# Late K and Q copied whole and split by GpSimd in the attention slots, and a new order of the work behind attention

### What is the reference?

```python
q = heads(layernorm(x) @ W_q); k, v = heads(ctx @ W_kv)        # 16 heads of 16
x = x + tanh(g_xattn) * (softmax(q @ k.T * 16 ** -0.5) @ v @ W_proj + b_proj)
h = layernorm(x)                                               # 2048 rows
top, e = top_k(h @ gate_w.T, 2); w = softmax(top)
ffn(h, up, down) = (silu(h @ up_gate.T) * (h @ up_value.T)) @ down.T
x = x + tanh(g_ffn) * (ffn(h, shared) + sum_k w[k] * ffn(h, expert e[k]))
```

### What does the change do?

K and Q of batches 2 and 3 are copied whole from PSUM by ScalarE into free parts of the tile of transposed rows, and GpSimd splits each of the four in one slot, 1 to 4, after which it is stored. The residuals of these four leave VectorE, which has only maxima there. Stores and loads of batches 0 and 1 have another order with separate semaphores for K and V, and TensorE's order ahead of slot 0 is another. Behind attention, layer norm rows, transposes, projection, first shared block and router have a new order. The router takes the gate weights, widened with zeros to 32 columns, as the stationary operand, and its result is transposed back. The routing arithmetic on VectorE is interleaved with the shared blocks in another order.

```diff
+WHOLE_ORDER = [(1, 2), (1, 3), (0, 2), (0, 3)]
+SPLIT_ORDER = [(1, 2), (0, 2), (1, 3), (0, 3)]
...
+        def whole(a, b):
+            n = WHOLE_ORDER.index((a, b))
+            return xnT[:, :, n * T:(n + 1) * T]
...
             send_k(0)
             send_v(0)
-            sp.wait_ge(kv_out[0], 16 * KV_OUTS)
+            send_q(0)
+            sp.wait_ge(k_out[0], 16 * QK_OUTS)
             for g in range(2):
                 load_rows(0, g, 1, k_unit, K_RUNS)
-            send_q(0)
-            sp.wait_ge(q_out[0], 16 * Q_OUTS)
+            sp.wait_ge(q_out[0], 16 * QK_OUTS)
             for g in range(2):
                 load_rows(0, g, 0, q_unit, Q_RUNS)
+            send_v(1)
+            sp.wait_ge(v_out[0], 16)
             for g in range(2):
                 load_v(0, g)
             for g in range(2, NG):
-                load_rows(0, g, 1, k_unit, K_RUNS)
-                load_rows(0, g, 0, q_unit, Q_RUNS)
-                load_v(0, g)
+                load_unit(0, g)
+            send_k(1)
+            send_q(1)
+            send_v(2)
+            send_max(0, 0)
+            send_v(3)
             for b in range(1, B):
-                send_k(b)
-                send_v(b)
-                send_q(b)
-                if b == 2:
-                    send_max(0, 0)
-            for b in range(1, B):
-                sp.wait_ge(kv_out[b], 16 * KV_OUTS)
-                sp.wait_ge(q_out[b], 16 * Q_OUTS)
-            with sp.Fori(0, B - 1) as b:
                 for g in range(NG):
-                    send_max(b * NG + g + 1, (g + 1) % NG)
-                    sp.wait_ge(pv_done, (b * NG + g) * TB + TB)
-                    load_unit(b + 1, g)
+                    u = (b - 1) * NG + g
+                    send_max(u + 1, (g + 1) % NG)
+                    if 1 <= u <= len(SPLIT_ORDER):
+                        a, late = SPLIT_ORDER[u - 1]
+                        send_parts(a, late, k_out[late] if a else q_out[late])
+                    if g == 0:
+                        sp.wait_ge(k_out[b], 16 * QK_OUTS)
+                        sp.wait_ge(q_out[b], 16 * QK_OUTS)
+                        sp.wait_ge(v_out[b], 16)
+                    sp.wait_ge(pv_done, u * TB + TB)
+                    load_unit(b, g)
...
+            def split_whole(n):
+                a, b = SPLIT_ORDER[n]
+                pool.wait_ge(whole_sb, WHOLE_ORDER.index((a, b)) + 1)
+                nc.gpsimd.tensor_copy(parts[:, b, a, 0, :, :], whole(a, b)).then_inc(split_step, 1)
+                pool.wait_ge(split_step, 3 * n + 1)
+                nc.gpsimd.tensor_tensor(whole(a, b), whole(a, b), parts[:, b, a, 0, :, :], ALU.subtract
+                                        ).then_inc(split_step, 1)
+                pool.wait_ge(split_step, 3 * n + 2)
+                nc.gpsimd.tensor_copy(parts[:, b, a, 1, :, :], whole(a, b)).then_inc(split_step, 1)
+                pool.wait_ge(split_step, 3 * n + 3)
+                nc.gpsimd.tensor_tensor(parts[:, b, a, 2, :, :], whole(a, b), parts[:, b, a, 1, :, :], ALU.subtract
+                                        ).then_inc(split_done, 1)
...
+                if 1 <= u <= len(SPLIT_ORDER):
+                    split_whole(u - 1)
...
+            def whole_k(b):
+                act.wait_ge(k_ps, b + 1)
+                nc.scalar.copy(whole(1, b), bank(K_BANK, 2)).then_inc(whole_sb, 1)
+
+            def whole_q(b):
+                act.wait_ge(q_ps, b + 1)
+                nc.scalar.mul(whole(0, b), bank(Q_BANK[b], 2), float(HD) ** -0.5).then_inc(whole_sb, 1)
+
             std_of(0, 1)
-            for b in range(B):
+            for b in range(2):
                 high_k(b)
-                if b == B - 1:
-                    copy_first_max()
                 copy_xnT(b)
                 mid_part(1, b)
                 copy_v(b)
-                if b + 1 < B:
-                    std_of(b + 1, b + 2)
-                    apply_rows(b + 1)
+                std_of(b + 1, b + 2)
+                apply_rows(b + 1)
                 high_q(b)
+                if b == 1:
+                    std_of(3, 4)
                 mid_part(0, b)
+            whole_k(2)
+            copy_xnT(2)
+            copy_v(2)
+            apply_rows(3)
             act.wait_ge(gates_in, 16 * 2)
             nc.scalar.activation(tanh_g[:, :], gates[:, :], ACT.Tanh).then_inc(tanh_done, 1)
+            whole_k(3)
+            whole_q(2)
+            copy_xnT(3)
+            copy_first_max()
+            copy_v(3)
+            whole_q(3)
...
+            std_of(0, B + 1)
+            std_of(1, B + 2)
             copy_out(UNITS - 1, (UNITS - 1) % 2)
...
-            std_of(0, B + 1)
-            std_of(1, B + 2)
-            for t in range(NT - TB, NT):
-                act.wait_ge(atT_ps, t + 1)
-                nc.scalar.copy(attnT[:, t % TB, :, :], turned(t).rearrange("p (c n) -> p c n", c=DC)).then_inc(atT_sb, 1)
+            for q in range(2):
+                act.wait_ge(atT_ps, NT - TB + 2 * q + 2)
+                nc.scalar.copy(attnT[:, 2 * q:2 * q + 2, :, :], bank(6 + q).rearrange("p (t c n) -> p t c n", t=2, c=DC)
+                               ).then_inc(atT_sb, 2)
+            copy_rowsT(0)
             std_of(2, B + 3)
-            copy_rowsT(0)
             copy_rowsT(1)
             std_of(3, B + 4)
             copy_rowsT(2)
             copy_rowsT(3)
+            act.wait_ge(logitT_ps, 1)
+            nc.scalar.copy(logitsT, bank(LOGIT_T_BANK)).then_inc(logitT_sb, 1)
...
             dve.wait_ge(const_step, 3)
-            max_pair(0, 0, 0)
-            max_pair(0, 1, 0)
-            resid_part(1, 2)
-            ln_shift(3)
-            max_pair(0, 2, 0)
-            max_pair(0, 3, 0)
-            max_pair(0, 4, 0)
-            max_pair(0, 5, 0)
-            resid_part(0, 2)
-            max_pair(0, 6, 0)
-            max_pair(0, 7, 0)
-            resid_part(1, 3)
-            for p in range(5):
-                max_pair(1, p, 1)
-            resid_part(0, 3)
-            max_pair(1, 5, 1)
-            max_pair(1, 6, 1)
-            max_pair(1, 7, 1)
+            for w in range(2):
+                for p in range(8):
+                    max_pair(w, p, w)
...
+            ln_apply(0, B + 1)
             normalise(UNITS - 1, B - 1, NG - 1)
             residual(NT - TB)
             stats2(2)
-            ln_apply(0, B + 1)
             ln_apply(1, B + 2)
-            for t in range(NT - TB + 1, NT + 1):
-                residual(t)
+            for t in range(NT - TB, NT, 2):
+                dve.wait_ge(proj_ps, t + 2)
+                nc.vector.scalar_tensor_tensor(x_sb[:, t:t + 2, :], bank((5, 2)[t % TB // 2]).rearrange(
+                    "p (t d) -> p t d", t=2), tanh_g[:, 0:1], x_sb[:, t:t + 2, :], ALU.mult, ALU.add).then_inc(x1_done, 2)
             stats2(3)
...
             project_k(2, 0)
+            project_k(2, 1)
             first_pair(0, 0)
-            project_k(2, 1)
+            project_v(2, (0, 1))
             first_pair(0, 1)
-            project_v(2, 0)
+            turn_xn(2)
             first_pair(0, 2)
-            turn_xn(2)
+            project_v(2, (2, 3))
             first_pair(0, 3)
-            project_v(2, 1)
+            project_k(3, 0)
             first_pair(0, 4)
+            project_k(3, 1)
+            first_pair(0, 5)
             project_q(2, 0)
-            first_pair(0, 5)
+            first_pair(0, 6)
             project_q(2, 1)
-            first_pair(0, 6)
-            project_k(3, 0)
             first_pair(0, 7)
-            project_k(3, 1)
+            turn_xn(3)
             turn_max(0, 0)
-            project_v(3, 0)
-            first_pair(1, 0)
-            turn_xn(3)
-            first_pair(1, 1)
-            project_v(3, 1)
-            first_pair(1, 2)
-            project_q(3, 0)
-            first_pair(1, 3)
+            for p in range(TB):
+                project_v(3, (p,))
+                first_pair(1, p)
             first_pair(1, 4)
-            project_q(3, 1)
+            project_q(3, 0, (0,))
             first_pair(1, 5)
+            project_q(3, 0, (1,))
+            project_q(3, 1, (0,))
             first_pair(1, 6)
+            project_q(3, 1, (1,))
             first_pair(1, 7)
             pe.wait_ge(ones_rows, 1)
             pe.wait_ge(rowsT_sb, B)
-            pe.wait_ge(resid_done, 2 * B)
+            pe.wait_ge(whole_sb, len(WHOLE_ORDER))
             slot(0, 0, 0, first=True)
...
             def router(b):
-                pe.wait_ge(rowsT_sb, B + b + 1)
-                for t in range(b * TB, (b + 1) * TB):
-                    for c in range(DC):
-                        last = mm(bank(7)[:, t * E:(t + 1) * E], xnT[:, c, t * P:(t + 1) * P], gate_sb[:, c, :],
-                                  c == 0, c == DC - 1)
+                pe.wait_ge(rowsT_sb, B + max(b, 1) + 1)
+                for c in range(DC):
+                    for t in range(TB):
+                        tok = b * T + t * P
```

(161 more changed lines are left out.)

38 lines of the change are left out of this document (14 added, 24 removed).

### What did one profiled run look like?

One profiled execution on the slowest core, in us unless ns is written; L12 is line 12 of the kernel. 1 busy time (PEld: TensorE's weight loads), 2 busy tenths in 40 slices (PEclk: granted clock), 3 DMA queues, 4 the chain that ended last, 5 costly groups with the idle time before them and its releaser, 6 DMA issues.

```text
span 549.7 us, 8931 instructions
## 1 busy us (share of the span) xinstructions
PE 518.2 (94%) x2968; PEld 326.6 (59%) x2968; DVE 300.8 (55%) x546; ACT 276.1 (50%) x441; POOL 155.3 (28%) x181
## 2 busy tenths in 40 slices
PE   8967979999999999999989999999999999999992
PEld 7624522333333333334448647669999999999992
DVE  3655676787888787875447487223233333323331
ACT  1734446777777777776553210212444445444430
POOL 4301422332221111111000000201565566566643
PEclk9988989999999999999998699999999999999997
DMA  7879663773556477500004001102334334443432
GB/s 261 283 216 304 208 189 110 183 192 91 163 163 163 122 202 197 120 4 3 19 2 151 3 0 39 45 33 86 59 60 67 67 60 64 64 66 58 68 49 29
DMA packets 44880, 58.59 MB, mean 107 GB/s; under 512 B 6352, under 2 KB 36688, under 8 KB 44336
## 3 DMA queue, kind: packets, MB, share of 16 engines
q1 hardware_dynamic: 29536, 36.12, 23.9%
q0 software_dynamic: 7488, 10.23, 11.9%
q10 hardware_dynamic: 7824, 11.81, 6.4%
HBM read 37.89 MB, written 20.05 MB: 105 GB/s over the span
## 4 chain that ended last, share of the span: by engine, by line
PE 80%; DMA 6%; DVE 5%; ACT 2%; issue 2%; SPq 2%; ACTq 1%; POOLq 0%; POOL 0%
PE ps L1049 64%; PE ps L1135 11%; DMA out<-unit_region 2%; DMA x_sb<-in_x 2%; PE ps L1143 2%; PE ps L1402 1%; DVE neg_max L764 1%; DVE rows L733 1%; ACT ctx_region L626 1%; DMA v_rows<-dn_region 1%; SPq L343 1%; DVE stats L721 1%; DVE dn_region L758 1%; SPq L327 1%; DMA qk_parts<-up_region 1%
## 5 line engine op out<-in xcount | busy, mean ns | idle before, releaser
L764 DVE TENSOR_REDUCE neg_max<-ps 128x2 f32<-128x1024 f32 x128 | 150.9, 1219 | 44.0 <-PE ps L1049 43.9
L626 ACT ACTIVATE ctx_region<-ps 128x512 f32<-128x512 f32 x256 | 140.1, 596 | 59.8 <-PE ps L1049 59.3
L1049 PE MATMUL ps<-unit_region 96*128 96x512 bf16 (+1 forms) x512 | 136.1, 387 | 13.4 <-DVE neg_max L764 6.0
L1049 PE MATMUL ps<-unit_region,ctx_region 128*128 128x128 f32 (+1 forms) x968 | 113.8, 274 | 0.0
L1049 PEld LDWEIGHTS ps<-unit_region 96*128 96x128 bf16 (+1 forms) x512 | 48.1, 99 | 108.8 <-ACT ctx_region L626 59.0
L1049 PEld LDWEIGHTS ps<-unit_region,ctx_region 128*128 128x128 f32 (+1 forms) x968 | 110.5, 189 | 0.6 <-issue 0.6
L1049 PE MATMUL ps<-dn_region,unit_region 128*128 (+1 forms) x330 | 78.2, 379 | 0.0
L532 POOL DMA_INDIRECT out<-unit_region x39 | 61.9, 1586 | 55.6 <-DMA out<-unit_region 52.4
L505 POOL DMA_INDIRECT unit_region<-x_rows,unit_region x39 | 38.7, 991 | 128.8 <-DVE unit_region L1003 86.9
L687 ACT COPY ctx_region<-up_region 128x1536 f32 x39 | 57.3, 1472 | 34.7 <-PE ps L1049 32.7
L1135 PE MATMUL ps<-ctx_region,unit_region 128*32 128x512 f32 x512 | 69.1, 611 | 1.6 <-ACT ctx_region L626 0.7
(11 more groups left out here) (141 smaller groups left out, 422.3 us busy)
## 6 DMA issues: line engine op xcount, KB each, us to landing
up_region<-in_w_upT ACTq DMA_DIRECT2D x9, 768.0 KB, 4.3
qk_parts<-up_region SPq DMA_DIRECT2D x32, 192.0 KB, 3.2
unit_region<-qk_parts SPq DMA_DIRECT2D x32, 192.0 KB, 4.4
v_rows<-dn_region SPq DMA_DIRECT2D x4, 1024.0 KB, 5.6
unit_region<-qk_parts SPq DMA_DIRECT2D x32, 128.0 KB, 4.3
unit_region<-v_rows SPq DMA_DIRECT2D x16, 256.0 KB, 5.0
dn_region<-in_w_downT ACTq DMA_DIRECT2D x9, 384.0 KB, 5.2
ctx_region<-in_ctxT SPq DMA_DIRECT2D x4, 512.0 KB, 10.7
```

Source lines behind the costliest of these rows:

```text
L626: nc.scalar.activation(probs[:, k % 8, :], bank(4 + k % 2), ACT.Exp).then_inc(exp_done, 1)
L764: nc.vector.tensor_reduce(neg_max[:, s, 2 * p:2 * p + 2], bank(2 * (p % 2), 2), AX.X, ALU.max, negate=True).then_inc(max_done, 1)
L1049: return nc.tensor.matmul(o_, w, m, start=start, stop=stop)
```

### What were the times without the change?

| what | value |
|---|---|
| median of 3 runs | 551.62 us (551.6 to 552.42) |
| profiled execution, its own time | 551.44 us |
| its span | 549.7 us |
| mean granted TensorE clock | 0.968 |
| busy: PE, DVE, ACT, POOL | 518.2, 300.8, 276.1, 155.3 us |
| chain that ended last | PE 80%, DMA 6%, DVE 5%, ACT 2% |

### Did it help?

The kernel now needs 4.1% less time.

The changed kernel takes 529.33 us (four runs: 531.15, 531.11, 527.08, 527.55), the kernel before 552.0 us beside it; the ratio is 0.9585, 95% interval 0.9542 to 0.9627. The profiled execution took 531.15 us, its span 529.4 us (mean granted clock 0.988); beside it the profiled execution before took 551.44 us, so the two traces are 20.3 us apart. The four times stand in two pairs whose mean granted clocks are 0.988 and 0.995.

A forecast was written before the change was run, and what follows sets the result against it. The prediction took TensorE to bound the places where the change acts. Its terms ahead of slot 0 and behind attention gave 551.6 - 10.5 - 5.5 = 535.6 us; it predicted 536 us, range 530 to 543.

The forecast's parts named there:

- The gain ahead of slot 0: First term, before the first attention slot: slot 0 starts near 67 us instead of near 78, gaining 10 to 11 us.
- Rows 3 us earlier: Ahead of slot 0: sending Q of batch 0 before the V rows brings unit 0's rows about 3 us earlier.
- 27 us of matmuls and 4 us of stalls: Ahead of slot 0: TensorE's time counted from the landing of unit 0's rows to the start of slot 0.
- the departure of the residuals and second parts: Ahead of slot 0: K and Q of batches 2 and 3 need one copy of about 1 us each; VectorE keeps only maxima.
- Behind attention, forecast 5 to 6 us: Second term, after the attention slots: shared block in the gap, narrow router and earlier routing leave 5 to 6 us gained.
- about 10 us ahead: Behind attention: a shared block filling the gap and four 32-column router tiles side by side put TensorE about 10 us ahead.
- VectorE's row marks and first shared addition: Behind attention: these come before the table's matmuls, so TensorE waits about 4 us there.
- GpSimd, priced at zero: In four attention slots of about 12 us: 7 to 8 us of splitting beside 3 us of its own fits, costing nothing.
- The rival that did not come: In four slots, splits delay the maxima's parts by 3 to 4 us each while clock dips eat gains: about 555 us; slower 0.04.

### Why the direction was right and the size too small

**The main cause.** The change gained 22.7 us (552.0 to 529.33 us, ratio 0.9585). Most of it is made ahead of the first attention slots: with only that front part of the change the kernel took 534.43 us, 17.0 us less than before, and with only the part behind attention 546.94 us, 4.5 us less. The cause in the front is that TensorE no longer waits, for VectorE above all, and that its granted clock then stays up. Between the landing of unit 0's rows and the first scores it idled 7.58 us before and 1.43 us after, 6.2 us less (from 35 to 50 us it was busy 14.17 of 15 us, before 9.56), and the mean clock of the stretch rose from 0.92 to 1.00.

What the clock alone is worth there was measured: the kernel before with nothing but unused transposes in TensorE's gaps took 544.53 us and had the result of unit 0 5.4 us earlier, though its rows landed when they had before. That is what the falls cost the kernel before up to that point. The profiled execution of the changed kernel kept one fall, in slot 0, for 1.6 us, so by estimate some 4 of the 14.0 us that its front gained are clock and 10 are shorter waits, earlier rows and work moved ahead of them. Over the whole span the mean granted clock went from 0.968 to 0.988, but part of that is the end, where TensorE is done. While it worked, the clock was at half for 27.3 us before and for 6.8 us after; half of the difference, 10.2 us, bounds the clock's part of the whole gain from above.

**The gain ahead of slot 0, forecast at 10 to 11 us: the step that failed.** Its mechanisms were right and its size was not. The first exponential came 12.8 us earlier (77.26 to 64.49 us), and slot 0 itself was 1.3 us shorter, 14.0 us up to the copy of unit 0's result. Inside the term:
- Its parts do not add up to it. Rows 3 us earlier than 37.04 us, 27 us of matmuls and 4 us of stalls put slot 0 at 65 us, 13 us earlier than the 78 us it started from, and not at the 67 us that the forecast wrote down. With 13 us in the sum it would have said 533 us.
- Unit 0's rows were to come about 3 us earlier. TensorE took them up at 35.83 instead of 37.04 us, 1.2 us earlier, because Q's last part (23.27 to 24.50 us) holds its store back and the last load took 4.58 us to land.
- From there 27 us of matmuls and 4 us of stalls were counted. The matmuls took 26.8 us and the stalls 1.4 us, so the first scores stood at 64.08 us. This outweighs the late rows.
- The clock had no term here. The forecast quoted a clock of 0.89 from 35 to 50 us and priced nothing for it, and the stretch of slot 0, 0.57 from 77 to 85 us before, was not read at all. In the trace slot 0 gave 1.3 us (16.9 to 15.6 us), and 2.9 us in a second execution of the changed kernel whose slot 0 kept the full clock (14.0 us).
- That the departure of the residuals and second parts pays was right: with the old split put back into the changed kernel it took 534.76 us, 5.4 us more. The remaining gain of the front, by difference 11 to 12 us of 17.0, is the new order of TensorE's work, the new sends, and the clock that they keep.

**Behind attention, forecast 5 to 6 us: right in size and mechanism, with two misses that cancel.** The traces give 5.9 us, the part alone 4.5 us. TensorE was to get about 10 us ahead, and did: counted from the last exponential it was ready for the table's matmuls 10.0 us earlier. It then waited for VectorE's row marks and first shared addition, forecast at 4 us, measured 2.53 us. The clock fell after that wait, and the table's 32 matmuls took 4.54 us where they took 2.93 us before: 1.6 us more, which was not forecast. That the shorter wait and the slower table make up for each other is luck. Much of the 10 us is clock: the old router's stretch at half clock lasted 13.65 us, and in the kernel with only the front changed, where it lasted 6.8 us, the old code behind attention took 3.4 us less. The narrow router took 1.95 us for all four batches; the old one took 3.64 us for two at full clock and 6.83 us for the other two at half clock.

**GpSimd, priced at zero: right.** 6.3 us for a split against the 7 to 8 us forecast, and the slots keep 12.2 us. The Trainium skill's "GPSIMD Engine Reference", section "Engine selection", puts GpSimd at about half VectorE's speed for elementwise work with two inputs and at roughly line rate with one. Here its subtraction took 2.13 us where VectorE's of the same shape took 1.22, a factor of 1.75, and its one-input cast took 1.04 us, half of the subtraction.

**The range.** It was 530 to 543 us around 536, and 529.33 us lies 0.7 us below it. The gain was forecast at 16 us. The traces give 20.3: 14.0 in the front, 5.9 behind attention and 0.4 between. The median gives 22.7, since it lies between two executions at 531.1 us, one of them the profiled one, and two at 527.1 and 527.6. The likeliest time came from one trace with one clock history; the changed kernel's own executions spread over 4 us, with mean clocks of 0.988 and 0.995.

**The rival that did not come.** Splits delaying the maxima, about 555 us: no slot became longer.

**What stays open.** That two of the four executions reached 527 us without a fall of the clock is worked out from their mean clocks and was seen in no trace. How the front's 11 to 12 us divide between the new order and the new sends was not separated, and no kernel with the table's wait filled was run. Why slot 0 lost its clock in one execution and kept it in another is open too.

### What carries over to other kernels?

Where TensorE waits several times in a stage, price the waits and then read the granted clock of the stage after each: the clock's loss comes behind the wait, in work that looks busy, and mostly goes with the wait. Then add the parts of a term once more: here they gave 2 us more than the figure that went into the sum. Moving work into the slack of an idle engine costs nothing while its spans (here 6.3 us in slots of 12.2 us with 3 us of its own work) leave room. A part that makes one engine early pays only with work standing ready where that engine would next wait: the new router alone brought 1.4 us, with the new order around it 4.5 us.

### What did the runs show of the hardware?

The clock fell to half, 1.2 of 2.4 GHz, in two kinds of places. The first is behind waits of TensorE. Ahead of the first attention slot of the kernel before it fell towards the end of waits of 5.08 and 3.31 us, and 1.5 us after one of 2.67 us, inside another of 0.91 us. The Trainium skill's "TensorE: Matmul & The Clock Gate", section "HAM oscillation — how this bites in real kernels", warns of idle gaps of TensorE; the trace agrees there. With the gaps filled by unused transposes the profiled execution had no fall up to the end of attention. Yet a wait is not enough to tell. The changed kernel's first slot fell to half in one execution behind waits of only 0.83 and 0.47 us and kept the full clock behind the same two waits in another; the slot took 15.6 and 14.0 us. And a wait of 2.07 us at 35.83 us was followed by no fall.

Behind attention it fell with hardly a gap. The old router loads 128 x 128 weights for every 8 streamed columns; in 294 to 298 us of the kernel before, TensorE and its weight loads were both busy 4.00 of 4.00 us, and the clock went down at 299.3 us and stayed at 0.50 up to 313 us. With the front changed it fell twice, each time as a part of the old router ended. With transposes between the router's matmuls it fell inside the router in the one execution with a trace (0.67 in 292 to 296 us, again busy 4.00 of 4.00). With the narrow router in its place and TensorE busy only 2.48 of 4 us, it stayed at 1.00. A TensorE that is busy with weight loads is thus not safe from losing its clock, and here was less safe than one with short gaps.
